# The last two attentions: operand stacks sent from SBUF to SBUF in eight-row blocks, on two queues

**Trace summary.** The page is one execution under the profiler, slowest core; times in us unless marked ns, Lnnn a source line. Parts: engine busy times, 40 slices in busy tenths (PEclk is TensorE's granted clock), DMA queues, the critical chain, the costliest instruction groups (busy, mean ns, idle before and its releaser), DMA issues. The chain is left out here.

```text
span 584.6 us, 9704 instructions; the slowest of 8 cores (571.8 to 584.6 us)
## 1 busy us (share of the span) xinstructions
PE 431.4 (74%) x3467; PEld 246.9 (42%) x3467; DVE 345.4 (59%) x711; ACT 241.9 (41%) x475; POOL 195.7 (33%) x236
## 2 busy tenths in 40 slices
PE   5306486689799999999997798999796338824753
PEld 3103243244244344443343797878575104511222
DVE  0304878887866876866732289898961961254222
ACT  0135574554658487664464243343321005200330
POOL 3145757433503522230001089888811000010000
PEclk9656667787989999999999599999988756975587
DMA  6466336446142403213000521111110201000000
GB/s 165 116 190 206 111 109 163 127 160 199 25 116 71 108 30 91 52 42 91 3 2 1 188 77 37 55 39 54 36 46 11 63 18 39 5 13 28 1 1 9
DMA packets 39086, 42.37 MB, mean 72 GB/s; under 512 B 4212, under 2 KB 32102, under 8 KB 38656
## 3 DMA queue, kind: packets, MB, share of 16 engines
q1 hardware_dynamic: 38240, 39.50, 24.1%
q10 hardware_dynamic: 800, 2.26, 1.1%
HBM read 34.39 MB, written 7.28 MB: 71 GB/s over the span
## 5 line engine op out<-in xcount | busy, mean ns | idle before, releaser
L1149 DVE TENSOR_REDUCE m_mx<-m_ring 128x2 f32<-128x512 f32 x128 | 81.9, 684 | 34.5 <-PE m_ring L1300 33.4
L1044 ACT ACTIVATE m_E<-m_Sc 128x1024 f32<-128x1024 f32 x64 | 62.0, 1022 | 34.9 <-PE m_Sc L1328 34.7
L425 PE MATMUL c_L<-held_c_phi,c_xT 128*128 128x128 f32 x512 | 64.5, 281 | 0.7 <-ACT c_xT L301 0.7
L425 PEld LDWEIGHTS c_L<-held_c_phi,c_xT 128*128 128x128 f32 x512 | 63.2, 198 | 3.5 <-ACT c_xT L301 1.1
L322 ACT ACTIVATE c_E<-c_L 128x1024 f32<-128x1024 f32 x32 | 32.8, 1024 | 52.5 <-PE c_L L434 50.4
L359 DVE TENSOR_REDUCE c_M<-c_L 128x128 bf16<-128x1024 f32 x32 | 38.7, 1208 | 17.3 <-PE c_L L425 17.3
L989 ACT ACTIVATE m_W<-m_W,m_bs 128x128 f32<-128x128 f32 (+1 forms) x128 | 46.1, 444 | 2.7 <-POOL m_W L907 2.7
L284 POOL TENSOR_TENSOR c_half_sum<-c_E 128x512 f32<-128x512 f32 x32 | 40.5, 1266 | 18.0 <-ACT c_E L322 16.3
L1300 PE MATMUL m_ring<-m_maskq,held_identb 128*128 128x512 bf16 x128 | 41.3, 407 | 0.0
L907 POOL TENSOR_TENSOR m_W<-m_W,m_future 128x1024 f32<-128x1024 f32 x16 | 37.4, 2354 | 8.7 <-DMA m_W<-gates_g_dram 8.7
L1328 PE MATMUL m_Sc<-m_maskk,held_identb 128*128 128x512 bf16 x128 | 38.8, 384 | 0.0
(11 more groups left out here) (300 smaller groups left out, 801.9 us busy)
## 6 DMA issues: line engine op xcount, KB each, us to landing
m_W<-gates_g_dram SPq DMA_DIRECT2D x8, 1024.0 KB, 8.2
m_b_parts<-m_bparts SPq DMA_DIRECT2D x16, 256.0 KB, 3.6
c_We<-in_c_W SPq DMA_DIRECT2D x16, 256.0 KB, 2.7
m_bq<-m_b_parts SPq DMA_DIRECT2D x32, 96.0 KB
m_bk<-m_b_parts SPq DMA_DIRECT2D x32, 96.0 KB
m_a_parts<-m_aparts SPq DMA_DIRECT2D x32, 64.0 KB
m_aq<-m_a_parts SPq DMA_DIRECT2D x32, 48.0 KB
m_ak<-m_a_parts SPq DMA_DIRECT2D x32, 48.0 KB
```

Source lines behind the costliest of these rows:

```text
L425: mm = pe.matmul(L[:, u % RING, b, :], xT[:, b, tt * P:(tt + 1) * P], phi[:, c * P:(c + 1) * P], start=b % 4 == 0, stop=True, skip_group_c ...
L1044: act.activation(E[:, (2 * g + kt) % 4, :, :], Sc[:, i, :].rearrange("p (j q) -> p j q", j=GJ), ACT.Exp, scale=SCALE).then_inc(pair_free[i ...
L1149: dve.tensor_reduce(mx[:, qt, col:col + 2], src.rearrange("p (c k) -> p c k", c=2), AX.X, ALU.max).then_inc(done, 1)
```

**Old kernel.**

| | us |
|---|---|
| time before, median of 3 runs | 585.81 (584.38 to 591.06) |
| span of the profiled execution, slowest core | 584.6 |
| spans of its 8 cores | 571.8 to 584.6 |
| busy: PE, DVE, ACT, POOL | 431.4, 345.4, 241.9, 195.7 |

**Reference program.**

```python
# "d": self-attention of 16 heads; scores from 8 channels a head, values of 64
z = leaky_relu(x @ Wc.T + bc, 0.01)        # q 128, k 128, v 1024 columns
s = softmax(q_h @ k_h.T / sqrt(8))         # for each head
x = layernorm(x + leaky_relu(concat(s @ v_h) @ Wo.T + bo, 0.01))
# "e": causal attention of 16 heads over ctx_1024, values of 8 channels
x = layernorm(x + attention(x @ Wq.T, ctx @ Wk.T, ctx @ Wv.T) @ Wo.T + bo)
# "f": two ternary weight matrices, made from the latent weights
scale = clip(mean(abs(w), axis=1), 1e-5);  w = clip(round(w / scale), -1, 1) * scale
x = layernorm(x + relu(x @ (w_fc + gate * u @ fast_b @ v).T)**2 @ w_proj.T)
```

**Modification.** The trip of the parts through DRAM is dropped in "d" and "e" (the context's keys keep it). Each of the 12 eight-row blocks of a stack becomes a transfer of its own, from the SBUF tile of parts to the SBUF tile of the stack, and it is issued once the part that it needs has been cast. SyncE issues those of the queries and ScalarE those of the keys; in "e" each issues one half of the queries. The order of the pairs in the stack changes for "d" with it. The keys are projected, biased and split ahead of the queries, each in steps of 256 columns. In "d" the ternary step is moved behind the maxima, the transposition of its weights into "e" ahead of the stack wait, and the projection of the context into the loop over groups, behind the second group's outputs.

```diff
+PAIRED = {"q": (0, 0, 0, 1, 1, 2), "k": (0, 1, 2, 0, 1, 0)}
+def spread_part(eng, parts, dst, which, part, full, halves=(0, 1)):
+    for half in halves:
+        for slot, c in enumerate(PAIRED[which]):
+            if c == part:
+                at = HALF * half + HD * slot
+                eng.dma_start(dst[at:at + HD].rearrange("p h n -> p (h n)"),
+                              parts[HALF * half:HALF * half + HALF, part, :]).then_inc(full, 16)
+PAIRED_IN = 16 * 2 * 6
...
 # split_parts: with `each`, every cast counts on that semaphore
 # SyncE
-                sp.wait_ge(parts_done, 1)
-                sp.dma_start(dram.rearrange("t c p n -> p (t c) n"), parts[:].rearrange("p t c n -> p (t c) n"))\
-                    .then_inc(parts_out, 16)
-                sp.wait_ge(parts_out, 16)
-                load_stack(sp, dram[0], qst, "q", stack_in)
-                if wide:
-                    load_stack(sp, dram[1], kst, "k", stack_in)
+                for part in range(PARTS):
+                    sp.wait_ge(part_done[0], part + 1)
+                    spread_part(sp, parts[:, 0], qst, "q", part, stack_in, (0, 1) if wide else (0,))
 # ScalarE
-                for t in range(NZ):
-                    act.wait_ge(z_full, t + 1)
+                for n, t in enumerate(reversed(range(NZ))):
+                    act.wait_ge(z_full, n + 1)
                     act.activation(z[:, t, :], Sc[:, 0, 512 * t:512 * t + S], ACT.Identity,
                                    bias=(bq, held[f"{tag}_bk"])[t][:, 0:1]).then_inc(z_done, 1)
+                for part in range(PARTS):
+                    act.wait_ge(part_done[NZ - 1], part + 1)
+                    if wide:
+                        spread_part(act, parts[:, 1], kst, "k", part, stack_in)
+                    else:
+                        spread_part(act, parts[:, 0], qst, "q", part, stack_in, (1,))
                 if wide:
                     ffn.keep_low_rank(act, A[:, 0, :])
+                if not wide:
+                    ffn.keep_turned(act, 0, Zc[:, :])
                 act.wait_ge(row_full, 1)
                 act.activation(nmT[:, :], A[0:H, 1, 0:S], ACT.Copy, scale=-1.0).then_inc(nm_done, 1)
-                ffn.keep_turned(act, 0 if wide else 1, A[:, 0, :])
-                if wide:
-                    context.keep(act, A[:, 1, :])
+                if not wide:
+                    ffn.keep_turned(act, 1, A[:, 0, :])
...
                     keep(g)
+                    if wide and g == 1:
+                        context.keep(act, A[:, 1, :])
 # VectorE
-                dve.wait_ge(z_done, NZ)
-                if wide:
-                    ch.link(dve.scalar_tensor_tensor(zl[:], z[:], 0.01, z[:], ALU.mult, ALU.max))
-                split_parts(dve, ch.link, zl[:], rest[:], lambda c: parts[:, :, c, :], parts_done)
+                for n, t in enumerate(reversed(range(NZ))):
+                    dve.wait_ge(z_done, n + 1)
+                    if wide:
+                        ch.link(dve.scalar_tensor_tensor(zl[:, t], z[:, t], 0.01, z[:, t], ALU.mult, ALU.max))
+                    split_parts(dve, ch.link, zl[:, t], rest[:, t], lambda c: parts[:, t, c, :], part_done[t],
+                                part_done[t])
...
-                if wide:
-                    ffn.ternary(dve, 0, A[:, 0, :])
-                else:
+                if not wide:
                     ffn.ternary(dve, 1)
...
                 if wide:
+                    ffn.ternary(dve, 0, A[:, 0, :])
                     context.split(dve, A[:, 0, :])
 # TensorE
-                    pe.wait_ge(stack_in, 2 * STACK_IN + ONES_IN)
+                    pe.wait_ge(stack_in, 2 * PAIRED_IN + ONES_IN)
                     pe.wait_ge(v_done, NV)
                 else:
-                    pe.wait_ge(stack_in, STACK_IN)
+                    ffn.turn(pe, 0, Zc[:, :])
+                    pe.wait_ge(stack_in, PAIRED_IN)
                     pe.wait_ge(context.stack_in, STACK_IN + ONES_IN)
...
-                ffn.turn(pe, 0 if wide else 1, A[:, 0, :])
-                if wide:
-                    pe.wait_ge(nm_done, 1)
-                    pe.wait_ge(ffn.t_done[0], 1)
-                    context.project(pe, A[:, 1, :], A[:, 0, :])
+                if not wide:
+                    ffn.turn(pe, 1, A[:, 0, :])
...
                     outputs(g)
+                    if wide and g == 1:
+                        pe.wait_ge(ffn.a_done[0], 1)
+                        context.project(pe, A[:, 1, :], A[:, 0, :])
```

More of the change, by code:

```diff
@@ L1382, in _, with load_stack @@
                       "b.output": output})
-def load_stack(sp, src, dst, which, full):
-    for half in range(2):
+def load_stack(eng, src, dst, which, full, halves=(0, 1)):
+    for half in halves:
         half_rows = slice(HALF * half, HALF * half + HALF)
@@ L1398, in load_stack @@
                 block = src[0:n, half_rows].rearrange("c (d h) n -> c d (h n)", d=HD)
-            sp.dma_start(dst[rows].rearrange("p h n -> p (h n)"), block).then_inc(full, 16)
+            eng.dma_start(dst[rows].rearrange("p h n -> p (h n)"), block).then_inc(full, 16)
 STACK_IN = 16 * 2 * len(BLOCKS)
@@ L1411, in ones_rows, with split_parts @@
         sp.dma_start(kst[row:row + 1], w["ones_row"]).then_inc(full, 16)
-def split_parts(dve, link, src, rest, parts, done):
-    link(dve.tensor_copy(parts(0), src))
-    link(dve.tensor_tensor(rest, src, parts(0), ALU.subtract))
-    link(dve.tensor_copy(parts(1), rest))
+PAIRED = {"q": (0, 0, 0, 1, 1, 2), "k": (0, 1, 2, 0, 1, 0)}
+def spread_part(eng, parts, dst, which, part, full, halves=(0, 1)):
+    for half in halves:
+        for slot, c in enumerate(PAIRED[which]):
[4 more added lines that the diff above has]
+PAIRED_IN = 16 * 2 * 6
+def split_parts(dve, link, src, rest, parts, done, each=None):
+    ins = dve.tensor_copy(parts(0), src)
+    if each is not None:
+        ins.then_inc(each, 1)
+        dve.wait_ge(each, 1)
+    else:
+        link(ins)
+    link(dve.tensor_tensor(rest, src, parts(0), ALU.subtract))
+    ins = dve.tensor_copy(parts(1), rest)
+    if each is not None:
+        ins.then_inc(each, 1)
+        dve.wait_ge(each, 2)
+    else:
+        link(ins)
     dve.tensor_tensor(parts(2), rest, parts(1), ALU.subtract).then_inc(done, 1)
@@ L1593, in attention @@
         parts = sc.sb("parts", [P, NZ, PARTS, S], BF16)
-        dram = nc.dram_tensor(f"{tag}_parts_dram", (NZ, PARTS, P, S), BF16).ap()
         qst = sc.sb("qst", [P, PAIRS, S], BF16)
@@ L1608, in attention @@
         nt = NormTiles(sc)
-        (consts, xres_done, x_turned, xT_done, z_full, z_done, leaky_done, chain, parts_done, parts_out, stack_in,
+        part_done = [sc.sem(f"part_done{t}") for t in range(NZ)]
+        (consts, xres_done, x_turned, xT_done, z_full, z_done, leaky_done, chain, stack_in,
          v_full, v_read, v_done, max_full, max_done, row_full, nm_done, mrow, scores, exp_done, pv_done, kept, rz_done,
@@ L1613, in attention @@
             sc.sem(n) for n in (
-                "consts", "xres_done", "x_turned", "xT_done", "z_full", "z_done", "leaky_done", "chain", "parts_done",
-                "parts_out", "stack_in", "v_full", "v_read", "v_done", "max_full", "max_done", "row_full", "nm_done",
+                "consts", "xres_done", "x_turned", "xT_done", "z_full", "z_done", "leaky_done", "chain",
+                "stack_in", "v_full", "v_read", "v_done", "max_full", "max_done", "row_full", "nm_done",
                 "mrow", "scores", "exp_done", "pv_done", "kept", "rz_done", "head_full", "head_read", "on_done",
@@ L1781, in _ @@
                 pe.wait_ge(xT_done, 1)
-                pe.matmul(Sc[:, 0, 0:S], wq[:, :], xT[:, :], start=True, stop=True).then_inc(z_full, 1)
                 if wide:
@@ L1785, in _ @@
                         .then_inc(z_full, 1)
+                pe.matmul(Sc[:, 0, 0:S], wq[:, :], xT[:, :], start=True, stop=True).then_inc(z_full, 1)
                 for n in range(NV):
```

**Forecast.** The prediction took the waits for the operand stacks as the bound in both attentions: 7.5 + 5.6 - 1.5 = 11.6 us of 585.8, with 1 us kept back, gave 575.2 us, range 571.5 to 581.

**Outcome.** The edit saved 2.4% of the run time.

The changed kernel took 570.49 us (median of 4 runs, 569.37 to 573.35), the kernel before 585.89 us in the same comparison; the ratio is 0.9764, 95% interval 0.9728 to 0.9800, which is 13.8 us (11.7 to 15.9) of 585.89. The span of the profiled execution is 568.1 us on its slowest core, core 2. All ratios leave out executions in which the cores of one die ran at a lower clock and took longer.

A forecast was written before the change was run, and what follows sets the result against it.

The forecast's parts named there:

- The place and the sign: Both attentions: the maxima wait for operand stacks, PE idling 14.69 us (wide) and 13.10 us (narrow); faster by over 1%: 0.84.
- The wide stack: Wide attention: two queues issue twelve blocks each at 0.66 us, so the stack lands at about 465, 7.5 us sooner.
- The narrow stack: Narrow attention: six issues per queue land by 528, ternary step holds VectorE until 528.99; first maximum 5.6 us sooner.
- The loads of the kernel before: Both attentions: store, landing and six or twelve loads of 0.66 us each; the last lands 5 to 6 us after issue.
- What is given back: Context's projection, 2.2 us of PE, leaves the maxima-row wait (about 0.5 us) for the PE-bound loop: about 1.5 us net.
- The ternary step: Wide attention: the step (460.97 to 468.13), hidden in the stack wait, moves to where VectorE idles 16.93 us.
- The 1 us held back for slow issues: Whole kernel: 1 us of the summed gain kept back in case issues are slower than the rows.

**Why the prediction was right, and where it missed.**

**The main cause.** The kernel is faster because the operand stacks of both attentions are complete sooner: first scores 16.74 us after the start of the wide block in place of 23.60, and 10.36 us in place of 15.28 in the narrow one, 11.8 us together. Walking from the kernel before to the changed one, with the kernels that were run in between:

| step | wide | narrow |
|---|---|---|
| two queues and keys first, still six loads a stack from DRAM, 4 KB packets | -1.89 | +0.09 |
| twelve blocks of 64 source rows in place of the six loads, still from DRAM, 512-byte packets | -1.29 | -1.42 |
| no store and second trip | -2.49 | -2.32 |
| each block sent as its part is cast | -1.19 | -1.27 |
| sum | -6.86 | -4.92 |

No single part carries it. With the second queue alone taken out of the changed kernel, 7.8 of the 11.8 us are gone, since issuing then sets the end. With the trip through DRAM and the old form of loads kept on two queues, 10.0 are gone: by the table 2.7 for the form, which keeps mostly 2 or 3 packets in flight for 16 transfer engines, 4.8 for the trip and 2.5 for the later start. The form counts for more than its row says, since its smaller packets were a loss: in 512-byte packets the old loads were 4.4 and 2.8 us later than the blocks. What sending the keys first gives by itself was not measured; every variant of the changed kernel has it.

**The place and the sign.** The prediction said that in both attentions TensorE waits for the stacks alone (14.69 and 13.10 us), and that an earlier stack moves all that follows. That was so: of the stretches behind the first scores only the loop and the wait for the maxima row changed by design (below), and 0.40 us more in the rest of the narrow attention has no known cause.

**The wide stack, 7.5 us predicted, 6.86 measured.** It was reckoned with twelve issues at 0.66 us, the last ending 13.8 us after the start of the block, and 2.4 us to land. Two queues that issue at once took 0.76 us for each on the cores of even number and 0.69 us on the others, so the last issue ended at 14.6 us in the mean, and the landing took 2.15 us. The issues were the term that was too small, by 0.8 us, and the landing made good 0.25 of it.

**The narrow stack, 5.6 us predicted, 4.92 measured.** The prediction let the ternary step hold the first maximum, with the stack there at 10.0 us after the start. The step ended at 11.0 us, as reckoned, but the stack came at 10.4, and VectorE waited 0.43 us more for its scores: the transfers, not VectorE, set the first maximum, at 11.3 us. That is 0.3 us of the miss. The other 0.4 us were in the core that was read: its first scores came 15.71 us after the start before the change, those of the eight cores 15.28 in the mean.

**The loads of the kernel before.** The prediction read a chain of a store, its landing and issues of 0.66 us, with 5 to 6 us behind the last issue as a mere landing time. That was the step read wrongly, and it didn't spoil the sum, since it was taken over from the rows as a whole. With the same loads on two queues the last issue of the wide attention ended 13.2 us after its start in place of 18.0, and yet the data came only 1.9 us sooner: the 5 to 6 us were the work of a few engines, not latency. In the changed kernel, with 8 engines to a block by the count of its four-byte packets (192 for 24 blocks, against 52 for the 12 loads before), 2.15 us were left.

**What is given back, 1.5 us predicted, 0.36 measured.** Out of the wait for the maxima row 0.55 us were won (0.5 predicted), but the loop grew by 0.91 us, not 2. Both are differences of means, and with the old order put back they came again (4.16 and 18.4 us). The 2.2 us of the projection had been read at the granted clock of its old place. The view by windows of its two places, in which the third figure from the end is the granted clock, before and then after:

```profile
484.50:486.60 2.10, 2.07 (x8) 1.69 (x10) 0.26 (x1) 0.47 (x1) 0.00 (x0) 0.50 0.02 4
```

```profile
485.60:486.80 1.20, 1.20 (x12) 0.99 (x10) 0.00 (x0) 0.96 (x2) 0.00 (x0) 1.00 0.00 0
```

In the old place, behind VectorE's maxima, TensorE had been half idle (busy 4.73 of 9.9 us) and ran at 0.50 (1.2 GHz); in the loop, where it was busy 10.56 of 11.5 us, the clock was 1.00 (2.4 GHz), and the same matmuls took 1.2 us.

**The ternary step.** The prediction moved it behind the maxima as free there, and gave no price for leaving it. With it put back ahead of the maxima, the first maximum came 1.96 us later and both attentions took 1.3 us longer; the move is worth about that (the first figure holds on every core, the second is near the spread of such sums), and only together with the early stacks.

**The time.** The prediction was 575.2 us with a range of 571.5 to 581; the ratio makes it 572.1 us of 585.89, and the median of the runs, 570.49 us, lies 1 us under the range. The stretches of the two attentions give 11.0 us, against 11.6 in the sum; the rest of the difference, 2.8 us, lies ahead of them in unchanged code, whose length differs from core to core by up to 11 us, and is not explained. That the sum came so near is partly luck: the two stacks gave 1.3 us less than reckoned, and 1.1 us less was given back. The 1 us held back for slow issues was about their size (0.8 us in the wide attention), but the cheaper projection outweighed it.

**What to carry to other kernels.**

When a wait ends with a transfer, look at what lies between its last issue and its landing. About 2 us is what remains here when nothing holds the data up (2.15 in the wide attention, 2.5 in the narrow one); 5 us and more with the transfer engines at one or two tenths is a form that few engines can share. There a second queue gave little (1.9 us in the wide attention with the keys sent first, nothing in the narrow one) and smaller packets cost 3 to 5 us in the wide one; other outermost dimensions helped. Once the form is right the issues themselves set the end (0.67 us each here), and then a second queue pays, and so does starting as each piece is ready. Work that hid in such a wait has to be moved when the wait shrinks, and its price at the new place is to be read at the clock of the new place.

**What the runs showed of the hardware that was not expected.**

- The number of engines that share a transfer came from its form alone: with 192 packets of 4 KB or 1536 of 512 bytes for the same two stacks 2 to 3 were in flight at most times, with 52 four-byte packets beside the data in each of them, and in blocks of 64 source rows 5 to 6 in the mean, with 192, from DRAM as from SBUF.
- Small packets on few engines hold back the queue as well: six loads of 512-byte packets took 5.67 to 10.89 us to issue in the wide attention, against 3.85 to 4.62 us with 4 KB packets.
- Two queues that issue at the same time slow each other unequally: 0.76 us an issue on the four cores of even number and 0.69 on the others, the same in each of three kernels with direct blocks on two queues, against 0.67 us with one queue on all eight. By the Trainium skill, "DMA: Bandwidth & Descriptors", section "Rules for kernel authors", spreading transfers over several issuing engines saves only the sequencers' issue time and no bandwidth; the trace agrees, with 7.8 us saved in both attentions where issuing set the end and 1.8 us, the keys sent first, with the six loads in 4 KB packets, where few engines set it. In 512-byte packets it was 3.7 us: there the one queue was itself held back, and its last issue ended 24.1 us after the start of the wide block.
